# Resident tiles of x1 asked for in three portions, and the constants of two stages made one stage earlier

### Which function is being tuned?

```python
def _quant_act_int8(x):
    amax = jnp.maximum(jnp.quantile(jnp.abs(x), 1.0 - BOUNDARY_RANGE), EPS)
    s = QMAX / amax
    q = jnp.clip(jnp.round(x * s), QMIN, QMAX) / s
    return x + jax.lax.stop_gradient(q - x)
...
    h = _layernorm(x, ln_g, ln_b)
    h = _qlinear(h, w1)
    h = jax.nn.gelu(h, approximate=False)
    out = _qlinear(h, w2)
...
x = x + _L0_gnn_ref(_layernorm(x, axis=-1), edge_index, L0_gnn_W, L0_gnn_b)
x = x + _L0_ffn_ref(_layernorm(x, axis=-1)[None], ...)[0]
```

### What was edited?

Before, 28 resident tiles are asked for in the first search and 12 in the second. After, 8 are asked for in the first search, 8 at the beginning of the FFN's first stage, 8 more one at a time in its loop (one for every 8 tiles), and 16 in the second search. The buffers for h2 move down by four tiles. The constants of the FFN's first stage and of the second search (identities, a matrix of -128, a column of 128, zeroed candidates) are made by GpSimd in the first search rather than at the start of the FFN's first stage, and the waits for them go. Some waits of GpSimd on its own step counter get new numbers.

```diff
-    RES, EARLY = 40, 28
+    RES, EARLY, FIRST, LOOPED = 40, 24, 8, 8
...
-                load_resident(sp, 0, EARLY)
+                load_resident(sp, 0, FIRST)
...
+                nc.gpsimd.memset(cand2[:, :], 0.0).then_inc(s_pool, 1)
+                nc.gpsimd.memset(G[:, GC - P:GC], 0.0).then_inc(s_pool, 1)
+                nc.gpsimd.memset(neg[:, :], -128.0).then_inc(s_pool, 1)
+                nc.gpsimd.memset(pos[:, :], 128.0).then_inc(s_pool, 1)
+                nc.gpsimd.memset(identf[:, :], 0.0).then_inc(s_pool, 1)
+                pool.wait_ge(s_pool, 14)
+                nc.gpsimd.affine_select(out=identf[:, :], in_=identf[:, :], compare_op=ALU.not_equal, fill=1.0, base=0,
+                                        pattern=[[-1, P]], channel_multiplier=1).then_inc(s_pool, 1)
...
                         if isinstance(t.i, int) and t.t < 8:
+                            if t.t == 0:
+                                load_resident(sp, FIRST, EARLY - LOOPED)
                             return
                         sp.wait_ge(s_q, t.t - 7)
...
+                        if t.m == 8 and t.c == 3:
+                            k = t.i + (EARLY - LOOPED - 1)
+                            sp.dma_start(xres[:, bass.ds(k, 1), :].rearrange("p a d -> p (a d)"),
+                                         x1_dram[bass.ds(k * P, P), :]).then_inc(s_res, 16)
...
                 def _(pool):
-                    nc.gpsimd.memset(identb[:, :], 0.0).then_inc(s_id, 1)
-                    nc.gpsimd.memset(cand2[:, :], 0.0).then_inc(s_id, 1)
...
-                    pe.wait_ge(s_id, 6)
                     pe.wait_ge(s_kap, 1)
...
-                    act.wait_ge(s_id, 6)
                     act.wait_ge(s_kap, 1)
...
-                    dve.wait_ge(s_id, 6)
```

More of the change, by code:

```diff
@@ L1249, in build @@
     WAYS = 16
-    w1sum = sb(first, "w1_sums", [P, H], BF16)
-    ways_less, ways_unit = sb(first, "ways_less", [P, 4, WAYS]), sb(first, "ways_unit", [P, 3, WAYS])
+    consts = ExitStack()
+    w1sum = sb(consts, "w1_sums", [P, H], BF16)
+    ways_less, ways_unit = sb(consts, "ways_less", [P, 4, WAYS]), sb(consts, "ways_unit", [P, 3, WAYS])
+    identb, identf = sb(consts, "ident_bf16", [P, P], BF16), sb(consts, "ident_fp32", [P, P])
+    neg, pos = sb(consts, "minus128", [P, P], BF16), sb(consts, "plus128", [P, 1])
     def load_resident(sp, lo, hi):
@@ L1284, in build @@
         wrec = sb(c, "ffn_inverse", [P, 2])
-        identb = sb(c, "identb", [P, P], BF16)
         pgs = ps(c, "ffn_sums", [P, 4])
@@ L1335, in _ @@
                     nc.gpsimd.tensor_scalar(w, w, wrec[0:rows, n:n + 1], MAGIC, ALU.mult, ALU.add).then_inc(s_pool, 1)
-                    pool.wait_ge(s_pool, 10 + 2 * n)
+                    pool.wait_ge(s_pool, 16 + 2 * n)
                     nc.gpsimd.tensor_scalar(w, w, MAGIC - 1.0, MAGIC + 1.0, ALU.max, ALU.min).then_inc(s_pool, 1)
-                    pool.wait_ge(s_pool, 11 + 2 * n)
+                    pool.wait_ge(s_pool, 17 + 2 * n)
                     nc.gpsimd.tensor_scalar(q, w, -MAGIC, None, ALU.add).then_inc(s_tq, 1)
@@ L1525, in build @@
     with ExitStack() as top2:
-        identf = sb(top2, "range2_ident", [P, P])
         by_order = cand2[:, :].rearrange("p (k g) -> p g k", k=8)
@@ L1532, in build @@
             top16 = sb(c, "h_top", [P, 2, 16])
-            identb = sb(c, "h_ident", [P, P], BF16)
-            neg = sb(c, "h_neg", [P, P], BF16)
-            pos = sb(c, "h_pos", [P, 1])
             pT = [ps(c, f"h_pT{i}", [P, D], BF16) for i in range(4)]
             pu = [ps(c, f"h_pu{i}", [P, 512]) for i in range(2)]
-            s_id, s_kap, s_r, s_q, s_T, s_qt, s_u, s_G, s_A, s_top, s_c, s_dve = (sem(c, "h_" + n) for n in (
-                "constants_ready", "scales_ready", "rounded", "q_ready", "turned", "qT_ready", "multiplied",
+            s_kap, s_r, s_q, s_T, s_qt, s_u, s_G, s_A, s_top, s_c, s_dve = (sem(c, "h_" + n) for n in (
+                "scales_ready", "rounded", "q_ready", "turned", "qT_ready", "multiplied",
                 "gelu_ready", "abs_ready", "largest_ready", "kept", "dve_steps"))
@@ L1868, in _ @@
                         st.link(v.tensor_copy(amax[:, 1:2], find.trial[:, 0:1].bitcast(F32)))
+        consts.close()
         with ExitStack() as c:
```

### Where does the old version spend its time?

The page is one execution under the profiler, slowest core; times in us unless marked ns, Lnnn a source line. Parts: engine busy times, 40 slices in busy tenths (PEclk is TensorE's granted clock), DMA queues, the critical chain, the costliest instruction groups (busy, mean ns, idle before and its releaser), DMA issues. The chain is left out here.

```text
span 1379.4 us, 23962 instructions
## 1 busy us (share of the span) xinstructions
PE 1129.6 (82%) x6912; PEld 599.5 (43%) x6912; DVE 1197.9 (87%) x2517; ACT 737.9 (53%) x977; POOL 631.3 (46%) x402
## 2 busy tenths in 40 slices
PE   3599998999999999999999999999961488723222
PEld 3545554444454454445444444544431366510000
DVE  8778799898999999999998989999977599888887
ACT  7455564666566566656566666656641499700000
POOL 1245655565656566565656656565554123200000
PEclk8799999999999999999999999999985699955555
DMA  4345543655545464555545455554427999679999
GB/s 156 124 138 163 172 155 123 188 177 175 190 155 183 156 189 169 181 184 167 182 154 182 167 182 183 175 180 153 149 94 288 408 379 372 229 280 404 417 416 392
DMA packets 90375, 294.10 MB, mean 213 GB/s; under 512 B 13628, under 2 KB 13636, under 8 KB 90340
## 3 DMA queue, kind: packets, MB, share of 16 engines
q1 hardware_dynamic: 72036, 231.72, 48.3%
q10 hardware_dynamic: 11264, 40.97, 7.3%
q0 software_dynamic: 7040, 21.00, 4.9%
HBM read 149.74 MB, written 122.92 MB: 198 GB/s over the span
## 5 line engine op out<-in xcount | busy, mean ns | idle before, releaser
L947 PE MATMUL prod<-Whi,yhi 128*128 128x512 f16 x1264 | 377.1, 380 | 6.9 <-PEq L394 2.8
L947 PE MATMUL prod<-Whi,ylo 128*128 128x512 f16 x1264 | 376.9, 380 | 0.0
L947 PE MATMUL prod<-Wlo,yhi 128*128 128x512 f16 x1264 | 376.8, 380 | 0.0
L869 POOL TENSOR_TENSOR rows_b<-rows_b,lng 128x1024 f32<-128x1024 f32 x79 | 188.8, 2390 | 94.6 <-ACT rows_b L895 93.7
L303 POOL TENSOR_TENSOR rows_b<-rows_a,rows_b 128x1024 f16<-128x1024 f32 x40 | 85.3, 2131 | 255.6 <-ACT rows_b L291 248.8
L871 POOL TENSOR_TENSOR rows_b<-rows_b,lnb 128x1024 f32<-128x1024 f32 x79 | 188.6, 2388 | 6.2
L947 PEld LDWEIGHTS prod<-Wlo,yhi 128*128 128x128 f16 x1264 | 123.9, 98 | 149.9 <-issue 1.3
L947 PEld LDWEIGHTS prod<-Whi,ylo 128*128 128x128 f16 x1264 | 123.9, 98 | 149.7 <-issue 1.1
L947 PEld LDWEIGHTS prod<-Whi,yhi 128*128 128x128 f16 x1264 | 119.6, 98 | 145.7 <-issue 15.4
L989 DVE SCALAR_TENSOR_TENSOR mask<-rows_b,brk 128x1024 f32<-128x1024 f32 (+1 forms) x75 | 149.4, 1992 | 1.9 <-ACT rows_b L904 1.9
L281 ACT ACTIVATE rows_a<-rows_a,cf_x 128x1024 f32<-128x1024 f32 x79 | 97.9, 1240 | 89.3 <-DVE cf_x L242 89.3
(11 more groups left out here) (340 smaller groups left out, 1728.3 us busy)
## 6 DMA issues: line engine op xcount, KB each, us to landing
rows_a<-in_x SPq DMA_DIRECT2D x78, 512.0 KB, 4.5
x_rows<-x SPq DMA_DIRECT2D x78, 512.0 KB, 2.9
h_rows<-rows_b SPq DMA_DIRECT2D x78, 512.0 KB, 4.9
x_resident<-h_rows SPq DMA_DIRECT2D x78, 512.0 KB, 5.3
rows_a<-rows_b SPq DMA_DIRECT2D x160, 128.0 KB, 2.4
x_resident<-x_rows SPq DMA_DIRECT2D x40, 512.0 KB, 14.9
out_rows<-x_resident ACTq DMA_DIRECT2D x40, 512.0 KB, 5.5
o_x<-x_rows SPq DMA_DIRECT2D x38, 512.0 KB, 6.7
```

The lines of the kernel that those rows point to most:

```text
L869: nc.gpsimd.tensor_tensor(hs[:, b.slot, :], hs[:, b.slot, :], lng[:, :], ALU.mult).then_inc(S["h1_ready"], 1)
L947: last = nc.tensor.matmul(prod[t.odd][:, hh], y[:, t.odd, dd], W[:, d, hh], start=(d == 0 and y is yhi and W is Whi), stop=(d == DC - 1 an ...
```

### How fast was the old version?

| | |
|---|---|
| median of 3 runs | 1382.94 us (1381.51 to 1384.07) |
| profiled execution, its own time | 1381.14 us |
| its span in the profile | 1379.4 us |
| TensorE, VectorE, ScalarE, GpSimd busy | 82%, 87%, 53%, 46% |
| moved by DMA | 294.10 MB, mean 213 GB/s |
| first search | from about 1041.5 us |
| FFN's first stage | from about 1081 us |
| second search | from about 1202 us |
| last stage | from about 1228 us to the end |

### What was expected?

The prediction took VectorE as the bound, idle at the edge while the sync engine issued loads; 1382.9 - 9.5 (edge) - 0.8 (constants) + 2.5 (added FFN-stage loads) = 1375.1 us, forecast as 1375, between 1371.5 and 1380.

### What happened to the run time?

The kernel needs nearly the same time, 0.44% less.

The changed kernel takes 1376.29 us (median of 5 runs, 1375.22 to 1377.65) against 1382.94 us before: 6.65 us less, a ratio of 0.9956 with a 95% interval of 0.9945 to 0.9968. The profiled execution took 1377.65 us, its span is 1375.9 us.

What follows compares the result with a forecast made beforehand.

Steps and rivals of the forecast that it cites:

- The edge: From first search to FFN's first stage: VectorE's idle 11.6 us falls to 2.1 with fewer loads issued, 9.5 us less.
- What comes back: FFN stage: 16 more tiles share the queue; at 395 GB/s loads end some 2 us after VectorE would, 2.5 us lost.
- The constants: Made in GpSimd's idle time in the first search, they free the 0.82 us the FFN stage's first rounding waited.
- The second search: Its 16 tiles need about 20.5 us at 409 GB/s and it gives 24, so they cost nothing.
- The way to the other side: FFN stage: at 345 GB/s VectorE starves, about 19 us lost, kernel ends at about 1391 us; chance of slower 0.06.

### Why was the prediction right in the time and incomplete in its cause?

The main cause of the gain: 16 resident tiles instead of 28 stand in the queue ahead of the FFN stage's first own load, and only 8 of them are issued before the edge between the first search and that stage. So the edge holds VectorE 2.0 us instead of 11.6, and that load, the ninth h2 tile, is rounded 45.8 us after the first search began instead of 54.3. Both had to go. In a set of runs in which the kernel before took 1381.72 us, three other kernels show it. With the last 12 of the 28 loads only issued later, in the same order, the edge fell from 11.6 to 2.0 us and the kernel still took 1382.77 us, because VectorE then waited 9.49 us for the ninth h2 tile. With 16 tiles in the first search, none at the head of the stage, and the sync engine held at the edge until they had landed, VectorE waited for no load, but the edge was 10.17 us and the kernel took 1380.32 us. The same kernel without that hold took 1372.13 us.

**The edge.** The prediction said that the sync engine's issuing held the edge, that it would fall from 11.6 to 2.1 us, and that 9.5 us would be gained. The length came out: 2.02 us. The step from length to gain failed as a cause: a shorter edge alone gained nothing (1382.77 against 1381.72 us). In the kernel before, the queue was full from the first search until the ninth h2 tile had landed at about 1095.9 us, and VectorE waited 0.59 us for that tile. Its windows and the row of that tile:

```profile
1050.00:1060.00 10.00, 2.18 (x11) 1.75 (x11) 9.23 (x32) 0.00 (x0) 7.84 (x4) 0.50 1.03 413
...
1080.00:1100.00 20.00, 12.28 (x127) 9.90 (x128) 14.90 (x31) 11.77 (x15) 4.17 (x10) 0.67 1.03 407
```

```profile
1095.89 0.75 DVE L1672 TENSOR_SCALAR x_resident<-x_resident,kap 128x1024 f32<-128x1024 f32 x1 [0.59 <-DMA x_resident<-h_rows]
```

So the 11.6 us wait hid a second bound of nearly the same length. The prediction did not count it; that its sum came near is luck in this step, because the change removed both at once. It had the row in hand: the queue was full at 409 GB/s throughout the idle edge, so the first load asked for after the edge had to wait for that queue too.

**What comes back.** The prediction put 2.5 us on the 16 tiles moved into the FFN stage, by a rate of 395 GB/s estimated between two windows, and thought that it would show at the stage's end. The stage grew by 3.8 us, from 114.3 to 118.1, and most of it not at the end: the DMA gave 410 GB/s beside the busy engines. VectorE's waits for loads rose from 0.6 to 3.4 us, and 1.9 of these 2.8 us are at the head, in the wait for the ninth h2 tile (2.45 us where it was 0.59), because eight resident tiles (8 x 0.524 MB at 410 GB/s, about 10.2 us) are asked for just ahead of it. The loop's own extra loads show as three waits of 0.2 us late in the stage; the last microsecond is spread over small waits and slightly longer instructions. With the eight tiles asked for in the first search instead, where the queue had run dry (258 GB/s on average from 1060 to 1080 us), waits for loads fell from 3.4 to 0.7 us, the stage took 113.7 us, and the kernel took 1372.13 us, 0.9929 (0.9912 to 0.9945) of the kernel before where the changed kernel took 0.9956. The term was 1.3 us too small, as much as lies between 1375 and 1376.29 us; the measured gain is itself known to some 1.6 us only.

**The constants** of the FFN stage, made one stage earlier. The prediction gave them 0.8 us. The first rounding did come 0.9 us sooner after the edge, but with the constants made where they were before and the new portions kept the kernel took 1376.71 us, at the same ratio to the kernel before (0.9956, 0.9939 to 0.9973). What they add at the end is too small for these runs to show.

**The second search.** The prediction said that loading 16 resident tiles there instead of 12 costs nothing. The edge after it is 2.11 us in both, and from its start to the last stage's it took 26.0 us in both (1201.98 to 1227.96, and 1196.48 to 1222.48).

**The way to the other side** was that in the FFN stage the DMA would do no better than the 370 GB/s read there before, or worse, down to 345. It did not come: 370 GB/s had been VectorE's demand, not the DMA's limit. In the kernel before VectorE took 2.79 us for two tiles (from 1188.05 to 1190.84 us), which asks for 376 GB/s; with one more tile asked for in each turn of eight, the DMA moved 410 GB/s. A transfer rate read from a stretch in which the consumer is busy 20.00 of 20.00 us can be no more than the rate asked for.

### What carries over to other kernels?

When an engine sits idle at an edge, look for a second bound behind it before counting the wait as gain: ask for each thing that the next stage needs first when it can land at the soonest, given all that stands in the queue ahead of it. A read-ahead in a shared queue belongs where that queue would otherwise run dry, in a portion small enough to be through before the next stage's own first load; here 16 tiles fitted, 28 were too many and 8 left the queue empty. And an engine that only issues transfers can still hold a barrier, if it issues more than the queue takes in.

### What did the runs show of the hardware?

Issuing is cheap only while the queue has room. In the FFN stage of the changed kernel, where a tile is asked for only when its buffer comes free, issuing a load of 512 KB took 0.35 us (22 loads of h2 between 1085 and 1120 us), beside a DMA that moved 410 GB/s. In the kernel before, where 28 such loads were issued one after another, the last 13 took 15.79 us, 1.21 us each, close to the 1.28 us that a tile takes at 409 GB/s. The Trainium skill, page "DMA: Bandwidth & Descriptors", section "Issuing engines are not separate DMA queues", says that the time to initiate a DMA is usually small relative to the DMA itself. In those 13 loads it was not: the measured issue time of a loaded queue was near the transfer time, and the issuing engine held a block's edge by it, 11.60 us of VectorE's time.

How much the queue takes in can be estimated from the kernel with 16 tiles in the first search and the sync engine held until they had landed. Its last issue ended at 1064.1 us. From 1060 to 1078 us the DMA moved 385 GB/s, 6.9 MB, and after that next to nothing (6 GB/s). Less the 1.7 MB of the first 4.1 us at 410 GB/s, 5.2 MB were still to come when the last load had been issued, some 10 tiles of 0.524 MB.

The DMA reached 410 GB/s in the FFN stage while VectorE was busy all the time, ScalarE 95% and TensorE 88% (20.00, 18.98 and 17.60 of 20 us), and it kept between 403 and 415 GB/s from 1082 to 1182 us. VectorE's roundings took no longer for it (0.73 to 0.75 us in both kernels).
